# A causal mask taken out of a matmul's spare contraction rows, and constants that load in two parts, in a one-core transformer kernel

## The chip, the cores and the metric

The kernel runs on one core of a Trainium2 chip. The core has a matmul engine (TensorE, PE in the profile, with its weight loads as PEld), VectorE (DVE), ScalarE (ACT), GpSimd (POOL) and SyncE (SP), which only issues transfers here. Times are device microseconds (us) of one execution.

## The reference, cut to what matters

Sixteen sequences of 512 tokens with 128 features go through two "macaron" layers. The second one uses, twice for each sequence, a block with grouped causal attention and a mixture of experts:

```python
q, k = rope(x @ wq), rope(x @ wk)          # 16 query heads, 4 key heads, 8 dims each
scores = einsum('bhqd,bhkd->bhqk', q, repeat(k, 4)) / sqrt(8)
scores = where(causal, scores, -inf)
attn = softmax(scores, axis=-1)
out = einsum('bhqk,bhkd->bhqd', attn, repeat(v, 4)) @ wo
```

Before it stand a routed feed-forward of eight experts (twice) and one causal attention head of 128 dims; between the two blocks stands a linear attention. The change touches the maximum over keys in the grouped attention, and what the kernel does before its first layer.

## The kernel before, in words

The 16 sequences are worked in pairs, as two streams (s = 0 and 1) in 8 turns; turns 1 to 6 are one loop body. A stream's work in a turn is a row of stages: `ffn`, `attn0`, `ffn`, `pre`, `heads`, `moe`, `linear`, `pre`, `heads`, `moe`. Each engine has one program, and `weave` (line 409) sets its order: it merges the ticks of both streams by weights written in a table (`FFN_W`, `HEADS_W` and so on, lines 104 to 122), the same merge for every engine. So the order on an engine is fixed, and an instruction that waits holds up all that stands behind it, of the other stream too.

`pre` projects queries and keys, applies rope, and splits each number into three bf16 parts. SyncE then stacks the parts in partitions by transfers: `Qs` and `Ks` hold 9 products of parts x 8 dims = 72 rows each, of 128 that the matmul contracts over. The queries are written once into rows 0 to 23 (three transfers `Qs<-q_part`, L501), the keys nine times (`Ks<-k_part`, L505), and rows 24 to 71 of `Qs` are two copies of rows 0 to 23 (L511). All but the first three count up the semaphore `stacked`. Three rows at `MAXROW` (96) take the negated maximum later, against rows of ones in `Ks`.

`heads` has, for each of four key groups, a pass for the maxima and then the attention itself. The maxima pass (`mx_unit`, lines 716 and 1287) has 11 units a group, with one, two or four heads each. For a block t of 128 queries TensorE multiplies `Qs` with `Ks` over the (t+1) x 128 keys seen so far (L722), then adds the causal mask to the last 128 columns: a second matmul of the identity with a bf16 table of -1e30 above the diagonal, into the same bank (L724). VectorE reduces the bank to a negated maximum (L1295). That is 64 pairs of matmuls a `heads`, and 32 `heads` in a run. Banks come from a ring of three or four (`take_ring`), so TensorE waits for a reduction of three or four units before. GpSimd splits the maxima in three parts (L994 to L997), TensorE turns them, and a transfer puts them into `Qs`. Then `t_unit` (L762) makes transposed scores, ScalarE the exponentials (L915), GpSimd zeroes what the mask forbids (L1010), and `av_quad` (L776) multiplies with the values.

Before the first stage SyncE loads two sequences and then 31 arrays of constants, all on one queue and one semaphore (`loaded`, L470). VectorE meanwhile fills the unused rows of `Qs`, `Ks` and `Vp` (L1036 to L1047), waits for all constants, and scales weights by the norms' gains (L1048 to L1055); that raises `const_ready`. TensorE waits for it, folds two pairs of weights (L535, L536), and only then begins the first `ffn`, which stream 1 runs alone. GpSimd waits for `const_ready` too.

## Time and profile before

| | us |
|---|---|
| three runs | 3956.62, 3963.4, 3968.62 |
| median | 3963.4 |
| the profiled execution | 3968.11 |
| its span in the trace | 3966.4 |
| mean granted TensorE clock in it | 0.966 of full |

| engine | busy us | share of the span | instructions |
|---|---|---|---|
| TensorE matmul | 3473.6 | 88% | 22079 |
| TensorE weight load | 2066.8 | 52% | 22372 |
| VectorE | 2633.4 | 66% | 7347 |
| ScalarE | 1690.6 | 43% | 3059 |
| GpSimd | 1202.3 | 30% | 2308 |

Busy times are the union of an engine's instructions; a matmul's duration in a row holds its pipeline, so that two matmuls in a row overlap, and what one costs is the distance between starts. Line numbers in rows are those of the kernel before. The span is the trace's own, and the execution's time is 1.7 us longer.

### The profile page before, as it was taken

To read this page: it belongs to the slowest core of one execution; us is meant where nothing else is said; L and a number is where in the kernel's file an instruction comes from. 1 tells how busy PE (TensorE), PEld (TensorE's weight loads), DVE (VectorE), ACT (ScalarE), POOL (GpSimd) and SP (SyncE) were. 2 spreads that over 40 slices of the span, in tenths; PEclk is the share of its full clock that TensorE was granted. 3 is DMA by queue.
4 is the path that set the end of the run, shared out by engine and by line. 5 is a ranking of instruction groups with operands and counts; after the bars stand their busy time and mean duration, and the time that the engine had idled before them with its cause. 6 is when DMAs were issued, how large, how long until landed. Compare 5 with 4: busy or idle time off the path is not lost.

```text
span 3966.4 us, 74013 instructions
## 1 busy us (share of the span) xinstructions
PE 3473.6 (88%) x22079; PEld 2066.8 (52%) x22372; DVE 2633.4 (66%) x7347; ACT 1690.6 (43%) x3059; POOL 1202.3 (30%) x2308
## 2 busy tenths in 40 slices
PE   5788999899988988989889898898988988989897
PEld 3454555545554555545555455554555545555454
DVE  5676666757667576775767756666667675676754
ACT  1335344353443534435434454344443444434534
POOL 0124322242322432234222342223332234223333
PEclk9899999999999999999999999999999999999999
DMA  2000000100001001010010100101001010000000
GB/s 56 19 17 20 19 4 20 24 13 19 9 16 34 2 20 22 2 35 2 20 23 2 35 2 20 22 4 33 4 18 23 11 26 10 12 19 17 17 19 4
DMA packets 54429, 68.77 MB, mean 17 GB/s; under 512 B 6728, under 2 KB 52048, under 8 KB 52368
## 3 DMA queue, kind: packets, MB, share of 16 engines
q1 hardware_dynamic: 52080, 62.10, 7.4%
q8 instruction: 193, 3.16, 0.3%
q14 instruction: 236, 1.93, 0.2%
q10 hardware_dynamic: 1920, 1.57, 0.1%
HBM read 9.13 MB, written 4.19 MB: 3 GB/s over the span
## 4 chain that ended last, share of the span: by engine, by line
PE 66%; DVE 18%; issue 6%; ACT 4%; POOL 3%; DMA 1%; ACTq 1%; SPq 1%; DVEq 0%; POOLq 0%
PE bank L776 8%; PE bank L684 7%; PE bank L678 7%; PE bank L695 6%; PE bank L567 6%; PE bank L762 6%; PE bank L576 6%; PE bank L722 5%; DVE nmax L1295 4%; PE bank L529 2%; PE bank L542 2%; PE bank L724 2%; DVE stats L1060 1%; ACT work L915 1%; DVE XN L1084 1%
## 5 line engine op out<-in xcount | busy, mean ns | idle before, releaser
L1295 DVE TENSOR_REDUCE nmax<-bank 128x1 f32<-128x512 f32 (+3 forms) x1408 | 853.7, 638 | 306.9 <-PE bank L724 288.3
L915 ACT ACTIVATE work<-bank 128x512 f32<-128x512 f32 x1280 | 728.9, 597 | 542.0 <-PE bank L762 401.5
L1010 POOL TENSOR_SCALAR_AFFINE_SELECT work<-work 128x256 f32<-128x256 f32 (+1 forms) x1280 | 462.8, 366 | 1051.2 <-ACT work L915 1037.5
L974 POOL TENSOR_TENSOR work<-work 128x512 f32<-128x512 f32 x384 | 492.0, 1283 | 753.5 <-DVE work L1227 461.9
L722 PE MATMUL bank<-Ks,Qs 128*128 128x128 bf16 (+3 forms) x1937 | 506.4, 306 | 85.7 <-DVE nmax L1295 55.5
L1227 DVE SCALAR_TENSOR_TENSOR work<-work,bank 128x512 f32<-128x512 f32 x384 | 263.3, 686 | 452.2 <-PE bank L684 408.0
L695 PEld LDWEIGHTS bank<-w,work 128*128 128x128 f32 x3072 | 406.0, 195 | 175.9 <-issue 151.8
L762 PE MATMUL bank<-Qs,Ks 128*128 128x256 bf16 (+3 forms) x1930 | 438.1, 302 | 62.7 <-DVE nmax L1295 41.4
L678 PE MATMUL bank<-xT,w 128*128 128x512 f32 x768 | 413.4, 620 | 78.9 <-ACT work L877 78.3
L695 PE MATMUL bank<-w,work 128*128 128x128 f32 x3072 | 412.7, 279 | 6.9 <-POOL work L974 6.9
L684 PE MATMUL bank<-xT,w 128*128 128x512 f32 x768 | 408.4, 614 | 8.4 <-DVE work L1227 7.6
L724 PE MATMUL bank<-causalb,identb 128*128 128x128 bf16 x2048 | 399.4, 223 | 10.7 <-issue 7.0
L776 PE MATMUL bank<-work,Vp 128*32 128x512 f32 (+3 forms) x4096 | 369.8, 457 | 20.9 <-POOL work L1010 16.2
L874 ACT ACTIVATE work<-bank 128x512 f32<-128x512 f32 x384 | 227.5, 592 | 356.9 <-PE bank L678 356.3
L722 PEld LDWEIGHTS bank<-Ks,Qs 128*128 128x128 bf16 x2048 | 205.7, 101 | 296.6 <-DVE nmax L1295 134.9
L946 POOL TENSOR_TENSOR roots<-sums,minus_half 128x4 f32<-128x4 f32 (+1 forms) x128 | 149.2, 1166 | 687.9 <-DVE sums L1068 270.4
L576 PEld LDWEIGHTS bank<-W,work 128*128 128x128 f32 x2048 | 266.9, 192 | 117.6 <-issue 90.0
L824 ACT ACTIVATE work<-bank,b 128x512 f32<-128x512 f32 x256 | 175.9, 687 | 311.0 <-PE bank L567 311.0
L762 PEld LDWEIGHTS bank<-Qs,Ks 128*128 128x128 bf16 x2048 | 161.1, 99 | 245.5 <-DVE nmax L1295 123.1
L1143 DVE SCALAR_TENSOR_TENSOR X<-bank,wroute,X 128x128 f32<-128x128 f32 x960 | 267.0, 343 | 21.5 <-PE bank L576 14.3
L567 PE MATMUL bank<-xT,W 128*128 128x512 f32 x512 | 277.6, 627 | 0.4
L576 PE MATMUL bank<-W,work 128*128 128x128 f32 x2048 | 273.0, 277 | 0.2
(153 smaller groups left out, 4239.1 us busy)
## 6 DMA issues: line engine op xcount, KB each, us to landing
Qs<-Qs SPq DMA_DIRECT2D x64, 384.0 KB
Qs<-q_part SPq DMA_DIRECT2D x96, 128.0 KB
Ks<-k_part SPq DMA_DIRECT2D x288, 32.0 KB
Xin<-in_x SPq DMA_DIRECT2D x16, 256.0 KB, 5.0
out_x<-X SPq DMA_DIRECT2D x16, 256.0 KB, 2.3
w<-in_w SPq DMA_DIRECT2D x3, 768.0 KB
Qs<-nmaxT ACTq DMA_DIRECT2D x128, 12.0 KB
Qs<-Qs SPq DMA_DIRECT2D x32, 48.0 KB
```

Of the source, the lines that this page charges most:

```text
L567: mm(bank[:, S0[s] + e % 2, :], W1[:, e, :], x, start=True, stop=True).then_inc(z_ready[s].sem, 1)
L576: i = mm(bank[:, (Y1, Y0)[d % 2][s], t * P:(t + 1) * P], hT[s][:, d % 2, t * P:(t + 1) * P], W2[:, d, :], start=True, stop=True)
L678: mm(bank[:, S0[s], :], w13[:, 0, e, c * P:(c + 1) * P], x, start=True, stop=True)\
L684: mm(bank[:, S1[s], :], w13[:, 1, e, c * P:(c + 1) * P], x, start=True, stop=True)\
L695: i = mm(bank[:, (Y1, Y0)[e % 2][s], t * P:(t + 1) * P], gT[s][:, u % GR, t * P:(t + 1) * P], w2[:, e, c, :], start=(c == 0 and t == 0), s ...
L722: mm(bank[:, b, c * w:(c + 1) * w], Qs[s][:, g * REP + j, t * P:w], Ks[s][:, g, 0:w], start=True, stop=True)
L724: i = mm(bank[:, b, c * w + t * P:(c + 1) * w], identb[:, :], causalb[:, :], start=False, stop=True, skip_group_check=True)
L762: i = mm(bank[:, b, col:col + (T - q0) * P], Ks[s][:, g, kt * P:(kt + 1) * P], Qs[s][:, g * REP + j, q0 * P:], start=True, stop=True)
L776: i = mm(bank[32 * j:32 * j + 32, AV[s], q0 * P:], Vp[s][:, kt, g, :], E[s][:, (g * TU + u) % RING, col:col + (T - q0) * P], start=(kt == ...
L915: A(E[s][:, m % RING, :], bank[:, ring_bank(("t", (g, u)), s), :], ACT.Exp, scale=float(HD) ** -0.5).then_inc(e_ready[s].sem, 1)
L974: G.tensor_tensor(gT[s][:, u % GR, :], upT[s][:, u % 2, :], h1T[s][:, u % 2, :], ALU.mult)\
L1295: V_.tensor_reduce(nmax[s][:, g % 2, heads[0]:heads[0] + c, t], src, AX_X, ALU.max, negate=True).then_inc(mx_used[s].sem, 1)
```

## The change

Three things are altered.

**The mask.** `MAXROW` moves from 96 to 72, and rows 75 to 117 (43 rows, `MARK` on) of `Qs` and of a new copy of the keys, `Kd`, hold constant marks. Each row serves three neighbouring positions of a 128-block: the marks are powers of two in steps of 2^48, of one sign in the queries and the other in the keys, so that for one row the product is -2^30 or larger in size where the key is later than the query and -2^-18 where it is not. Each unit's matmul is now cut at the diagonal block: columns before it come from `Qs` x `Ks`, where the rows of `Ks` against the marks are zero, and the last 128 columns from `Qs` x `Kd`. The masking matmul is gone; a unit of block t = 0 has only the second part. `Kd`'s 72 key rows are filled by one more transfer in `pre`, which waits for all nine transfers into `Ks` (new semaphore `k_stacked`). The old row for clearing the maxima (99 to 101) moves to 118 to 120.

**The constants.** They load in two lists. Sequence 1, the identity and the seven arrays of the first `ffn` go first, the others after, sequence 0 last. TensorE's keep-warm matmuls and the transpose of the first stage wait for the identity alone, the first `ffn` for `ffn_loaded`, and the first `attn0` for `const_ready`.

**The set-up.** VectorE keeps two small fills and one cast. The fills, the marks and the scaling of weights go to GpSimd, behind its first `pow` (`set_up`). The two weight folds move from the start to the end of the first lone `layer0`.

```diff
-    MAXROW = 96
+    MAXROW = ROWS
+    MARK = MAXROW + PART
+    STEP, STRONG = 48, 30
+    CLEAR = MARK + -(-P // 3)
-    NSTACK = PART * PART + PART
+    NSTACK = PART + 1
+        Kd = pair("Kd", [P, KV, S], BF16)
         @block.sync
-            for stream in (1, 0):
-                sp.dma_start(Xin[stream][:, :, :], x_v[stream]).then_inc(x_loaded[stream].sem, 16)
+            sp.dma_start(Xin[1][:, :, :], x_v[1]).then_inc(x_loaded[1].sem, 16)
+            sp.dma_start(ident[:, :], ins["ident"]).then_inc(ident_loaded.sem, 16)
+            for dst, src in ffn_loads:
+                sp.dma_start(dst, src).then_inc(ffn_loaded.sem, 16)
             for dst, src in loads:
                 sp.dma_start(dst, src).then_inc(loaded.sem, 16)
+            sp.dma_start(Xin[0][:, :, :], x_v[0]).then_inc(x_loaded[0].sem, 16)
+            sp.wait_ge(const_ready.sem, 1)
...
-                        sp.dma_start(Ks[s][r:r + HD, :, :], k_part[s][:, a, :]).then_inc(stacked[s].sem, 16)
+                        sp.dma_start(Ks[s][r:r + HD, :, :], k_part[s][:, a, :]).then_inc(k_stacked[s].sem, 16)
...
                     sp.dma_start(Qs[s][c * QROWS:(c + 1) * QROWS, :, :], Qs[s][0:QROWS, :, :]).then_inc(stacked[s].sem, 16)
+                sp.wait_ge(k_stacked[s].sem, k_stacked[s].at(n, PART * PART * 16))
+                sp.dma_start(Kd[s][0:ROWS, :, :], Ks[s][0:ROWS, :, :]).then_inc(stacked[s].sem, 16)
         @block.tensor
-            pe.wait_ge(loaded.sem, 16 * len(loads))
-            pe.wait_ge(const_ready.sem, 1)
-            mm(bank[:, 0, 0:P], WkT[:, :], WqT[:, :], start=True, stop=True)
-            mm(bank[:, 1, 0:P], WvT[:, :], Wp[:, :], start=True, stop=True).then_inc(fold_pe.sem, 1)
-            pe.wait_ge(fold_ready.sem, 2)
+            pe.wait_ge(warm_ready.sem, 1)
...
                     for c, j in enumerate(heads):
-                        mm(bank[:, b, c * w:(c + 1) * w], Qs[s][:, g * REP + j, t * P:w], Ks[s][:, g, 0:w],
-                           start=True, stop=True)
-                        i = mm(bank[:, b, c * w + t * P:(c + 1) * w], identb[:, :], causalb[:, :],
-                               start=False, stop=True, skip_group_check=True)
+                        q = Qs[s][:, g * REP + j, t * P:w]
+                        if t:
+                            mm(bank[:, b, c * w:c * w + t * P], q, Ks[s][:, g, 0:t * P], start=True, stop=True)
+                        i = mm(bank[:, b, c * w + t * P:(c + 1) * w], q, Kd[s][:, g, t * P:w], start=True, stop=True)
         @block.gpsimd
+            def set_up():
+                for stream in range(2):
+                    own(G.memset(Vp[stream][:, :, :, :], 0.0))
+                    for b in range(2):
+                        own(G.memset(Vp[stream][:, :, b::2, DEN + b:DEN + b + 1], 1.0))
+                marks()
+                pool.wait_ge(loaded.sem, 16 * len(loads))
+                pool.nop(nofuse=True)
+                G.tensor_copy(causalb[:, :], causal[:, :])
+                G.tensor_scalar(mproj[:, :], mproj[:, :], gain[:, 0:1], None, ALU.mult)
+                G.tensor_scalar(gate[:, :], gate[:, :], gain[:, 1:2], None, ALU.mult)
+                G.tensor_scalar(w13[:, :, :, :], w13[:, :, :, :], gain[:, 1:2], None, ALU.mult)\
+                    .then_inc(const_ready.sem, 1)
...
             def ffn(n, f, s, batch):
                 yield from front(f, s, True, False)
+                if s == 1 and f.is_zeroth():
+                    set_up()
                 yield from idle(FFN - FRONT)
```

`marks()` makes three [128, 128] tables with ten `affine_select` and spreads them by six `tensor_copy` over partitions 64 to 127 of `Qs`, `Kd` and `Ks`. Each of its instructions waits for the one before.

The order of instructions shows the first place on TensorE: the end of the first lone `layer0` and the first units of the maxima pass, with the keep-warm matmuls (`zeros`) of the other stream between. Before:

```order
L706 MATMUL bank<-xT,mproj 64x512
L710 MATMUL bank<-mproj,xT 128x32 x4
L542 MATMUL bank<-zeros,identb 128x512 x4
L722 MATMUL bank<-Ks,Qs 128x512
L724 MATMUL bank<-causalb,identb 128x128
L722 MATMUL bank<-Ks,Qs 128x512
L724 MATMUL bank<-causalb,identb 128x128
L722 MATMUL bank<-Ks,Qs 128x512
L724 MATMUL bank<-causalb,identb 128x128
L542 MATMUL bank<-zeros,identb 128x512 x2
```

After (L753 and L754 are the two parts of a unit, L560 and L561 the folds):

```order
L735 MATMUL bank<-xT,mproj 64x512
L739 MATMUL bank<-mproj,xT 128x32 x4
L560 MATMUL bank<-WqT,WkT 128x128
L561 MATMUL bank<-Wp,WvT 128x128
L567 MATMUL bank<-zeros,identb 128x512 x4
L753 MATMUL bank<-Ks,Qs 128x384
L754 MATMUL bank<-Kd,Qs 128x128
L753 MATMUL bank<-Ks,Qs 128x384
L754 MATMUL bank<-Kd,Qs 128x128
L753 MATMUL bank<-Ks,Qs 128x384
L754 MATMUL bank<-Kd,Qs 128x128
L567 MATMUL bank<-zeros,identb 128x512 x2
```

Each pair of 512 and 128 columns has become one of 384 and 128, and the two folds stand here, ahead of the first wait for `stacked`.

On SyncE the second place is the end of a `pre`, with what is queued behind it. Before:

```order
L505 DMA Ks<-k_part 8x4x512 [waits part2_ready_1]
L505 DMA Ks<-k_part 8x4x512 x2
L511 DMA Qs<-Qs 24x8192 [waits q_stacked_1]
L511 DMA Qs<-Qs 24x8192
L485 DMA Xin<-in_x 128x4x128 [waits y_used_1]
L497 DMA Qs<-Qs 3x8192 [waits proj_ready_0]
```

After:

```order
L526 DMA Ks<-k_part 8x4x512 [waits part2_ready_1]
L526 DMA Ks<-k_part 8x4x512 x2
L532 DMA Qs<-Qs 24x8192 [waits q_stacked_1]
L532 DMA Qs<-Qs 24x8192
L534 DMA Kd<-Ks 72x2048 [waits k_stacked_1]
L506 DMA Xin<-in_x 128x4x128 [waits y_used_1]
L518 DMA Qs<-Qs 3x8192 [waits proj_ready_0]
```

The copy into `Kd` stands behind the two copies in `Qs` and ahead of the next sequence's load, and it is the last of the transfers that the maxima pass waits for.

The third place is the set-up. Before, VectorE runs it ahead of its first layer norm (`BN_STATS`):

```order
L1047 MEMSET Vp 128x8 x3
L1049 CAST identb<-ident 128x128 [waits loaded]
L1050 CAST causalb<-causal 128x128
L1052 TENSOR_SCALAR mproj<-mproj,gain 128x224
L1053 TENSOR_SCALAR gate<-gate,gain 128x4
L1054 TENSOR_SCALAR w<-w,gain 128x3072
L1060 BN_STATS stats<-Xin 128x6 [waits x_loaded_1]
```

After, the last part of it is on GpSimd, between its first and its second `pow` (`roots<-sums`):

```order
L990 AFFINE_SELECT ones_rows<-ones_rows 128x128 [waits pool_own]
L995 CAST Qs<-q_mark 64x8192 [waits pool_own] x2
L995 CAST Kd<-k_mark 64x2048 [waits pool_own] x2
L995 CAST Ks<-ones_rows 64x2048 [waits pool_own] x2
L1006 CAST causalb<-causal 128x128 [waits pool_own,loaded]
L1007 TENSOR_SCALAR mproj<-mproj,gain 128x224
L1008 TENSOR_SCALAR gate<-gate,gain 128x4
L1009 TENSOR_SCALAR w<-w,gain 128x3072
L1016 TENSOR_TENSOR roots<-sums,minus_half 128x4 [waits sums_ready_1] x2
```

The second `pow` now stands behind six casts and the scaling of 3300 columns of weights, and `const_ready` with it.

## Rows read from the trace of the kernel before

**Rows 1.** Page, part 1: busy us (share), instructions.
```profile
PE 3473.6 (88%) x22079; PEld 2066.8 (52%) x22372; DVE 2633.4 (66%) x7347; ACT 1690.6 (43%) x3059; POOL 1202.3 (30%) x2308
```

**Rows 2.** Page, part 4: the chain that ended last, by engine and by line.
```profile
PE 66%; DVE 18%; issue 6%; ACT 4%; POOL 3%; DMA 1%; ACTq 1%; SPq 1%; DVEq 0%; POOLq 0%
PE bank L776 8%; PE bank L684 7%; PE bank L678 7%; PE bank L695 6%; PE bank L567 6%; PE bank L762 6%; PE bank L576 6%; PE bank L722 5%; DVE nmax L1295 4%; PE bank L529 2%; PE bank L542 2%; PE bank L724 2%; DVE stats L1060 1%; ACT work L915 1%; DVE XN L1084 1%
```

**Rows 3.** Page, part 5: busy us, mean ns | idle before, releaser.
```profile
L1295 DVE TENSOR_REDUCE nmax<-bank 128x1 f32<-128x512 f32 (+3 forms) x1408 | 853.7, 638 | 306.9 <-PE bank L724 288.3
...
L974 POOL TENSOR_TENSOR work<-work 128x512 f32<-128x512 f32 x384 | 492.0, 1283 | 753.5 <-DVE work L1227 461.9
...
L724 PE MATMUL bank<-causalb,identb 128*128 128x128 bf16 x2048 | 399.4, 223 | 10.7 <-issue 7.0
```

**Rows 4.** Timeline, start us, us: maxima pass at full clock, 142 to 145.
```profile
142.16 0.27 PE L722 MATMUL bank<-Ks,Qs 128*128 128x256 bf16 x1
142.27 0.22 PE L724 MATMUL bank<-causalb,identb 128*128 128x128 bf16 x1
142.27 0.10 PEld L722 LDWEIGHTS bank<-Ks,Qs 128*128 128x128 bf16 x1
142.32 0.27 PE L722 MATMUL bank<-Ks,Qs 128*128 128x256 bf16 x1
```

**Rows 5.** Timeline: the first wait for the stack ends, 131 us.
```profile
131.36 0.61 PE L722 MATMUL bank<-Ks,Qs 128*128 128x512 bf16 x1 [19.41 <-DMA Qs<-Qs]
```

**Rows 6.** Waits: us, times, longest us.
```profile
DVE nmax L1295 <- PE bank L724: 288.3, 404, 11.7
PEld bank L722 <- DVE nmax L1295: 134.9, 200, 1.9
```

**Rows 7.** Windows: busy us by engine, PE clock, DMA share, GB/s.
```profile
605.70:610.90 5.20, 4.09 (x28) 3.03 (x27) 2.90 (x10) 0.60 (x2) 1.27 (x1) 1.00 0.74 151
0.80:9.00 8.20, 0.00 (x0) 0.00 (x0) 6.52 (x5) 1.28 (x1) 0.00 (x0) 1.00 0.69 188
```

**Rows 8.** Timeline: a turn's start, 604 to 615 us.
```profile
604.66 1.55 SPq L511 DMA_DIRECT2D Qs<-Qs  x2
611.76 0.39 PE L722 MATMUL bank<-Ks,Qs 128*128 128x512 bf16 x1 [1.44 <-DMA Qs<-Qs]
...
614.76 1.12 PE L529 MATMUL bank<-ident,XN 128*128 128x128 f32 x4 [1.59 <-DVE XN L1084]
```

**Rows 9.** Timeline: the other two kinds of start, 740 and 1765 us.
```profile
740.29 1.55 SPq L511 DMA_DIRECT2D Qs<-Qs  x2
751.27 0.10 PEld L722 LDWEIGHTS bank<-Ks,Qs 128*128 128x128 bf16 x1
...
1765.11 1.57 SPq L511 DMA_DIRECT2D Qs<-Qs  x2
1773.09 0.10 PEld L722 LDWEIGHTS bank<-Ks,Qs 128*128 128x128 bf16 x1
```

**Rows 10.** Timeline: the first 56 us, before the second layer norm.
```profile
28.42 0.86 DVE L1060 BATCH_NORM_STATS2 stats<-Xin 128x6 f32<-128x128 f32 x4
30.12 1.01 POOL L946 TENSOR_TENSOR roots<-sums,minus_half 128x4 f32<-128x4 f32 x1 [29.61 <-DVE sums L1068]
34.66 1.06 PE L561 MATMUL bank<-Wg,xT 128*128 128x8 f32 x8 [0.69 <-ACT xT L815]
55.10 1.01 POOL L946 TENSOR_TENSOR roots<-sums,minus_half 128x4 f32<-128x4 f32 x1 [23.97 <-DVE sums L1068]
```

**Rows 11.** Groups by shape, GpSimd: busy us, mean ns | idle before.
```profile
L1010 POOL TENSOR_SCALAR_AFFINE_SELECT work<-work 128x256 f32<-128x256 f32 x768 | 312.2, 412 | 482.8 <-ACT work L915 472.5 <-issue 0.2
L1010 POOL TENSOR_SCALAR_AFFINE_SELECT work<-work 128x128 f32<-128x128 f32 x512 | 151.2, 296 | 568.4 <-ACT work L915 564.9 <-issue 1.3
```

**Rows 12.** Timeline: two GpSimd instructions, the second waits for the first.
```profile
146.25 0.20 POOL L994 CAST nparts<-nmax 128x16 bf16<-128x16 f32 x1 [27.01 <-DVE nmax L1295]
146.60 0.23 POOL L995 TENSOR_TENSOR nrest<-nmax,nparts 128x16 f32<-128x16 f32 x1
```

85 lines of the change are left out of this document (55 added, 30 removed).

## The prediction

> **What bounds the kernel now.** I read the engines' busy shares first, then the chain that ended last, then the groups by line, and last the timeline of the few places where the change puts a wait. TensorE is busy for 88% of the span, VectorE for 66% [rows 1]. The reader should see in the chain that this is not one engine at its limit but one engine that is late most of the time: 66% of the chain is TensorE and 18% VectorE, and no line has more than 8% [rows 2]. The masking matmul L724 has 2%, the reduction L1295 4%. So work taken from TensorE is worth something, but only where TensorE is the late one. In the maxima pass the two trade places: VectorE waited 404 times for L724, and TensorE's weight load for a unit waited 200 times for a reduction [rows 6].
>
> **The masking matmul goes.** There are 2048 of them [rows 3]. Their duration (223 ns) holds the pipeline and is not their price. In the timeline a 256-column matmul starts at 142.16, the mask behind it at 142.27 and the next unit at 142.32: 0.11 us for 256 columns and 0.05 for 128, 0.16 for both, so 53 ns for 128 columns. Each of them has a weight load of 0.10 us beside it [rows 4], and the steps stay proportional to the columns, so the loads are hidden. A unit's pair has (t+1) x 128 columns and 128 more; after it has (t+1) x 128 in all, in two matmuls or, for t = 0, one. Each head loses 128 columns whatever its t: 2048 x 0.053 = 109 us of TensorE's time. The cut at the diagonal costs nothing by these rows, as there was a second matmul and a second load before.
>
> How much of the 109 us reaches the end? The chain gives 2% of 3966 us, 79 us, to L724; by rounding 59 to 99 [rows 2]. That is what the path loses if nothing else is late next. What is late next is the reduction: VectorE needs 638 ns a unit [rows 3], which does not change, and TensorE can't run further ahead than the ring of banks. Of 604 waits between the two, in 404 TensorE is the late one [rows 6], 67%. I take 79 x 0.67 = 53 us as the gain. The bounds are 0, if VectorE or the other stream's order takes all, and 109.
>
> The Trainium skill weighs against this. In "TensorE: Matmul & The Clock Gate", section "Back-to-back issue gap", it gives for streams of a weight load and a matmul about 81 ns for each matmul of 128 columns and 131 for 512. By that a matmul pays for being one, not for its columns, and cutting a 512 into 384 and 128 would give back most of what the mask's removal saves. Here the steps are 53 ns for 128 columns and 110 for 256, so the trace does not agree.
>
> **The copy into Kd.** It adds 32 transfers of 72 rows x 4 KB, 288 KB each, behind the two copies in Qs (384 KB each), and the maxima pass can't start before it. The price is how much later `stacked` is complete, L, less the slack at each start. Issued at 604.66, the two copies let the unit start at 611.76, where its wait for them ends: they land 7.1 us after the issue [rows 8]. From 605.7 to 610.9 us they move 151 GB/s at a DMA share of 0.74 [rows 7]; these 5.2 us leave 1.9 for issue and landing. The nine key transfers are issued before, so the wait for them should be over by then, and 288 KB (295 kB) more at 151 GB/s give L = 295 / 151 = 2.0 us. Bounds: 0, if the copy runs beside the others on engines that are idle; and 5, if it only starts when the two have landed, pays the 1.9 us again, and its pieces of 4 KB go slower than theirs of 16 by half (1.9 + 3.0). I take 2.0, as it is issued behind them at once.
>
> The trace's share of 0.74 is 12 of 16 engines. The Trainium skill, "DMA: Bandwidth & Descriptors", section "Queues, rings and completion order", has the reason: a copy is split over the largest count up to 16 that divides its slowest dimension, 12 for 24 rows. By the same rule 72 rows go to 12 too, to the same ones, so that the new copy can't use the idle four and the lower bound of 0 falls.
>
> Slack, by kind of start. (a) The start of a turn, eight times: the first has none, as TensorE waits 19.41 us for these copies alone [rows 5], and 2 us are lost. In the second the first unit has waited 1.44 us for them, but a few matmuls on TensorE waits 1.59 us more for VectorE's normalized input [rows 8], which hides most: 0.4 us lost. The other six look like that one or, in the loop, begin the unit later. I count 1 us for all seven. (b) Stream 0, sixteen times: copies at 740.29, first load of a unit at 751.27, 11.0 us; 3.9 us of slack, nothing lost [rows 9]. (c) Stream 1's second block, eight times: 1765.11 and 1773.09, 8.0 us, a slack of 0.9 us here [rows 9], and the units of the other stream that fill this time get shorter. I count 0.6 us each, 5 in all. Sum 8 us; with L = 0 nothing, with L = 5 about 2 + 3 + 3 x 7 for (a) and (c) at most and 1 to 1.5 x 16 for (b), some 60.
>
> **The first 55 us.** Before, nothing starts until all arrays are in and VectorE has scaled the weights: its first layer norm begins at 28.42, the first `ffn`'s matmul at 34.66, and the second `pow` on GpSimd runs at 55.10 [rows 10]. After, the norm needs only sequence 1 and the identity, 320 KB, which at the 188 GB/s of the first stretch [rows 7] take 1.7 us from 0.8 us on and some 2 us to land: about 4.2. The same 6.2 us lead to the first matmul, 10.4 us, where the 1.4 MB of the first list (7.5 us at that rate, in by about 9) are there. The `ffn` again takes 20.4 us to the second `pow`: due at 30.8 us, 24 us earlier. But GpSimd is in the set-up then. It starts behind the first `pow`, at about 4.2 + 2.7 = 7 us. Its price per column: 256 columns in 412 ns and 128 in 296 give 0.91 ns a column and 180 ns for the instruction; a cast of 16 columns takes 0.20 us, and what waits for it starts 0.15 us behind its end [rows 11, 12]. The casts have 2 x 8192 + 4 x 2048 = 24576 columns, 22.3 us and 1.1 for the instructions; causal table and weights 3428 columns, 3.1 and 0.7; ten selects of 296 ns, 3.0; nine fills, estimated as selects, 3; and 25 hand-overs to itself at 0.15, 3.8. Sum 37 us: it ends at 44 us. So the second `pow` runs at 44 and not at 30.8, and 55 - 44 = 11 us are won. Bounds: nothing but the `ffn` in the way, 24 won; or the rate of GpSimd's two-input operation, 512 columns in 1283 ns [rows 3], 2.15 ns a column beside the fixed 180: the casts 52 us, the weights 7, the end at 81, and 26 us lost. Copy and select have one input like the row I took. The fold of weights moves into the 19 us of waiting for the first copies [rows 5] and costs nothing there; at the start it stood in part of the time from 28.42 to 34.66, so without that wait it would be some 2 us. The load of sequence 0, now last, is first needed when stream 0 begins, behind the first lone `layer0`, long after. VectorE loses its fills, which lay beside the loads anyway.
>
> **Sum.** Profiled execution 3968.1 - 53 - 11 + 8 = 3912. It lies 4.7 us above the median of the three runs, so against 3963.4 the forecast is 3907, 1.4% faster. A difference of 0.3%, 12 us, is about what a measurement tells from none: faster is below 3951.5, slower above 3975.
>
> **The rivals** (times on the scale of the median).
> 1. *VectorE takes most of it.* The units are shorter on TensorE, and it waits for the reductions. For it: 200 waits of that direction already, and both engines busy in the pass. Against: 404 in the other. A third of the chain's share, 26 us, is left: 3963 - 26 - 11 + 8 = 3934.
> 2. *All of it arrives.* Shorter units also let the other stream's work come sooner: 99 us, the upper end of the chain's share, 20 us at the start and the copies nearly hidden at 3: 3847. Against: no engine is late everywhere.
> 3. *GpSimd's set-up is slow*, at two-input rate: 3963 - 53 + 26 + 8 = 3944. For it: GpSimd has never run a wide copy here. Against: the slope of the select.
> 4. *Matmuls cost by count, not by columns*, so that only the quarter with t = 0 saves: 13 us, 3963 - 13 - 11 + 8 = 3947. Against: rows 4. This is the skill's rule above.
> 5. *Slower: the copy into Kd lands late.* If L is 6 us, (b) loses 6 - 3.7 in each of 16, 37 us; (c) 6 - 2 in 8, 32; (a) 6 + 2 x 4.3 + 5 x 2, 25. Together 94: 3963 - 53 - 11 + 94 = 3993. It decides from L = 5 on, where the loss reaches the 64 us gained. For it: 7.1 us pass already for two copies, and it waits for a second semaphore. Against: 151 GB/s.
>
> **How the numbers follow.** Forecast 0.45, rival 1 0.17, rival 2 0.13, rival 3 0.13, rival 4 0.05, rival 5 0.07. The range reaches from near rival 2 to rivals 3 and 4: 3855 to 3952; the forecast's own part is 3885 to 3925. Faster: 0.44 of the forecast, 0.15 + 0.13 + 0.09 + 0.03, together 0.84. Slower by over 0.3%: 0.05 of rival 5 and 0.01 of rival 3, 0.06. The rest, 0.10, is within.
>
> **What the profile after would show.** TensorE's busy time in the pass lower by the mask's group, with 1536 + 2048 matmuls of two lines and steps of 53 ns per 128 columns; if the cut costs, the steps of 384 + 128 columns are above 0.22 us. The second `pow` at 44 us; at 31 the set-up is faster than the select, past 55 it loses. In the waits, TensorE for the copy Kd<-Ks mainly at the starts of turns and of stream 1's second block, 2 us at most; more than 4 us at stream 0's starts would be rival 5. VectorE's waits for the pass falling well below 288 us with TensorE's for the reduction rising above 135 would be rival 1. The forecast is wrong if the total moves by less than 30 us or by more than 80.

## The result and the profile after

The changed kernel takes 3950.2 us (median of 20 runs, 3934.5 to 3967.8), the kernel before, run beside it, 3964.5 (20 runs, 3956.6 to 3985.4): a ratio of 0.996, with a 95% interval of 0.9947 to 0.9974. The forecast was 3907. The direction is right, and the gain is 14 us in place of 57.

The profiled execution took 3945.7 us, its span 3943.8. First the page of the changed kernel: busy times, the chain that ended last by engine and by line, and the groups of the maxima pass (columns as in [rows 1 to 3]).

```profile
PE 3432.8 (87%) x21638; PEld 2036.6 (52%) x21860; DVE 2627.0 (67%) x7331; ACT 1686.8 (43%) x3059; POOL 1238.7 (31%) x2337
...
PE 64%; DVE 19%; issue 6%; ACT 4%; POOL 3%; DMA 2%; SPq 0%; ACTq 0%; DVEq 0%; POOLq 0%; another core or an unknown queue 0%
PE bank L805 8%; PE bank L707 7%; PE bank L713 7%; PE bank L724 6%; PE bank L594 6%; PE bank L603 6%; PE bank L791 5%; DVE nmax L1349 5%; PE bank L753 3%; PE bank L567 2%; PE bank L552 2%; PE bank L754 2%; ACT work L946 2%; DVE stats L1114 1%; DVE XN L1138 1%
...
L1349 DVE TENSOR_REDUCE nmax<-bank 128x1 f32<-128x512 f32 (+3 forms) x1408 | 850.1, 638 | 281.9 <-PE bank L754 261.4
...
L753 PE MATMUL bank<-Ks,Qs 128*128 128x384 bf16 (+2 forms) x1536 | 398.2, 289 | 102.9 <-DVE nmax L1349 57.1
...
L754 PE MATMUL bank<-Kd,Qs 128*128 128x128 bf16 x2048 | 364.3, 228 | 8.8 <-DVE nmax L1349 8.8
```

TensorE's busy time fell by 40.8 us, not by 109 [rows 1], though the masks are all gone. The chain hardly moved: TensorE 64% for 66 [rows 2], VectorE's reduction 5% for 4.

One turn is the best piece to look at, as six of the eight are the same code. Windows of the kernel before, then of the kernel after: us, busy us of each engine (instructions), granted clock, DMA share, GB/s. The last line of each is the third of the loop's turns as a whole; the two above it are its first 20 us and the 20 us behind them.

```profile
1559.29:1579.29 20.00, 17.16 (x73) 10.88 (x74) 13.60 (x24) 7.68 (x14) 5.82 (x6) 0.91 0.23 47
1579.29:1599.29 20.00, 14.53 (x88) 9.37 (x89) 13.03 (x48) 2.66 (x4) 2.18 (x2) 0.91 0.25 60
1559.29:2044.05 484.76, 429.14 (x2760) 257.09 (x2798) 327.32 (x916) 210.96 (x382) 150.30 (x289) 0.98 0.08 17
```

```profile
1540.77:1560.77 20.00, 17.16 (x73) 10.30 (x74) 13.55 (x24) 7.68 (x14) 5.78 (x6) 0.91 0.23 47
1560.77:1580.77 20.00, 12.35 (x68) 8.06 (x68) 10.90 (x42) 1.97 (x3) 2.22 (x2) 0.74 0.32 75
1540.77:2022.31 481.54, 423.18 (x2705) 251.89 (x2734) 326.67 (x916) 210.50 (x382) 150.29 (x289) 0.96 0.09 19
```

A turn has 256 masks, 13.6 us at 53 ns, and became 3.2 us shorter. The granted clock fell from 0.98 to 0.96. TensorE knows two levels here, 2.4 GHz (1.00) and 1.2 (0.50), so 0.91 and 0.74 in the second 20 us are 3.6 and 10.4 us at the lower one. What TensorE did ahead of that is in the timeline of those 20 us, before and then after (start us, us, the idle time before in brackets):

```profile
1580.51 1.16 PE L695 MATMUL bank<-w,work 128*128 128x128 f32 x8 [0.47 <-POOL work L974]
1584.78 1.48 PE L542 MATMUL bank<-zeros,identb 128*128 128x512 bf16 x3 [3.11 <-DMA Qs<-Qs]
```

```profile
1562.04 1.16 PE L724 MATMUL bank<-w,work 128*128 128x128 f32 x8 [0.47 <-POOL work L1046]
1570.18 1.49 PE L567 MATMUL bank<-zeros,identb 128*128 128x512 bf16 x3 [6.98 <-issue]
```

It stood idle for 6.98 us in place of 3.11. Both times it came back at half clock, and in the changed kernel it stayed there longer. The same holds for the whole run: a mean clock of 0.966 over 3966 us is 270 us at the lower level, 0.950 over 3944 us is 394. All 20 runs of the changed kernel lie at 0.943 to 0.954.

The waits of TensorE and of its weight load on VectorE, in the changed kernel (us, times, longest us). L753 and L754 are the maxima pass, L780 the turning of the maxima, L791 the transposed scores:

```profile
PE bank L791 <- DVE nmax L1349: 57.4, 127, 1.3
PE bank L753 <- DVE nmax L1349: 57.1, 71, 2.0
PE bank L780 <- DVE nmax L1349: 44.9, 16, 4.0
...
PE bank L753 <- DMA Kd<-Ks: 27.5, 11, 16.0
...
PEld bank L791 <- DVE nmax L1349: 134.3, 264, 1.6
PEld bank L753 <- DVE nmax L1349: 124.0, 168, 2.2
...
PEld bank L754 <- DVE nmax L1349: 10.9, 8, 1.4
```

And one row of the kernel before, where L762 is the transposed scores:

```profile
PEld bank L762 <- DVE nmax L1295: 123.1, 255, 1.6
```

VectorE's wait for a unit fell only from 288 to 261 us. The weight load's wait for a reduction in the pass is exactly what it was: 124.0 + 10.9 = 134.9 [rows 6]. Behind the pass, at the transposed scores, it rose from 123.1 to 134.3. The sign that rival 1 asked for, above 135 in the pass, isn't there in this kernel. So one has to look at where 109 us of work went when neither engine waits much more for the other.

### The profile page after: what moved, and what is told of

The parts are those of the page before. It is cut to its first block, busy times and chain, and to the rows that moved or that the text cites. A ratio compares the mean times of both kernels' runs of the same rounds, so it can differ in the third digit from the quotient of the medians.

```text
span 3943.8 us, 73148 instructions
## 1 busy us (share of the span) xinstructions
PE 3432.8 (87%) x21638; PEld 2036.6 (52%) x21860; DVE 2627.0 (67%) x7331; ACT 1686.8 (43%) x3059; POOL 1238.7 (31%) x2337
## 4 chain that ended last, share of the span: by engine, by line
PE 64%; DVE 19%; issue 6%; ACT 4%; POOL 3%; DMA 2%; SPq 0%; ACTq 0%; DVEq 0%; POOLq 0%; another core or an unknown queue 0%
PE bank L805 8%; PE bank L707 7%; PE bank L713 7%; PE bank L724 6%; PE bank L594 6%; PE bank L603 6%; PE bank L791 5%; DVE nmax L1349 5%; PE bank L753 3%; PE bank L567 2%; PE bank L552 2%; PE bank L754 2%; ACT work L946 2%; DVE stats L1114 1%; DVE XN L1138 1%
## 5 line engine op out<-in xcount | busy, mean ns | idle before, releaser
L791 PE MATMUL bank<-Qs,Ks 128*128 128x256 bf16 (+3 forms) x1936 | 440.3, 302 | 82.0 <-DVE nmax L1349 57.4
L724 PEld LDWEIGHTS bank<-w,work 128*128 128x128 f32 x3072 | 401.7, 193 | 178.4 <-issue 152.4
L707 PE MATMUL bank<-xT,w 128*128 128x512 f32 x768 | 424.4, 635 | 72.8 <-ACT work L908 71.8
L753 PE MATMUL bank<-Ks,Qs 128*128 128x384 bf16 (+2 forms) x1536 | 398.2, 289 | 102.9 <-DVE nmax L1349 57.1
L713 PE MATMUL bank<-xT,w 128*128 128x512 f32 x768 | 412.0, 619 | 7.0 <-DVE work L1281 6.2
L724 PE MATMUL bank<-w,work 128*128 128x128 f32 x3072 | 407.0, 277 | 8.0 <-POOL work L1046 8.0
L754 PE MATMUL bank<-Kd,Qs 128*128 128x128 bf16 x2048 | 364.3, 228 | 8.8 <-DVE nmax L1349 8.8
L753 PEld LDWEIGHTS bank<-Ks,Qs 128*128 128x128 bf16 x1536 | 155.2, 103 | 293.2 <-DVE nmax L1349 124.0
L791 PEld LDWEIGHTS bank<-Qs,Ks 128*128 128x128 bf16 x2048 | 160.9, 98 | 247.2 <-DVE nmax L1349 134.3
```

The source lines that it names most:

```text
L707: mm(bank[:, S0[s], :], w13[:, 0, e, c * P:(c + 1) * P], x, start=True, stop=True)\
L713: mm(bank[:, S1[s], :], w13[:, 1, e, c * P:(c + 1) * P], x, start=True, stop=True)\
L724: i = mm(bank[:, (Y1, Y0)[e % 2][s], t * P:(t + 1) * P], gT[s][:, u % GR, t * P:(t + 1) * P], w2[:, e, c, :], start=(c == 0 and t == 0), s ...
L753: mm(bank[:, b, c * w:c * w + t * P], q, Ks[s][:, g, 0:t * P], start=True, stop=True)
L791: i = mm(bank[:, b, col:col + (T - q0) * P], Ks[s][:, g, kt * P:(kt + 1) * P], Qs[s][:, g * REP + j, q0 * P:], start=True, stop=True)
```

## Experiments

Each kernel is compared with the kernel before, run beside it; the differences below are between these medians. For the changed kernel it is -14.3 us.

**1. The masks alone** (the kernel before without L724; the signal moves to the matmul that is left, which the cut below doesn't show).

```diff
-                        i = mm(bank[:, b, c * w + t * P:(c + 1) * w], identb[:, :], causalb[:, :],
-                               start=False, stop=True, skip_group_check=True)
```

> The kernel before with the masking matmul L724 left out and nothing else altered (the maxima are then taken over the whole diagonal block, so that part of the computation is missing). It has the saving of 109 us on TensorE alone, without the copy into Kd and without the new start. Theory A (clock): TensorE idles more at the starts of heads, the granted clock falls from 0.966 to about 0.95, and the gain is small, 20 to 30 us: about 3940. Theory B (the copy into Kd took the gain): without it the clock stays near 0.96 and the 53 us of the prediction come out: about 3911. Theory C (VectorE is next late in the pass): a gain of 20 to 40 us with TensorE's waits for the reduction up by as much as its work fell, and the clock hardly lower.

Measured: 3944.7 against 3960.7, -16.0 us; ratio 0.9959 (0.9943 to 0.9974). Of 109 us of TensorE's work 16 arrive, with nothing else changed. The row of its trace that gives the granted clock, and its waits (here L722 is the pass and L760 the transposed scores):

```profile
core 0: 3957.3 us, clock 0.952
```

```profile
DVE nmax L1293 <- PE bank L722: 242.2, 303, 11.5
...
PEld bank L760 <- DVE nmax L1293: 160.8, 281, 1.6
...
PEld bank L722 <- DVE nmax L1293: 148.5, 192, 2.0
```

All seven runs lie at a clock of 0.951 to 0.957, the 18 runs of the kernel before beside them at 0.962 to 0.969. So the fall of the clock comes with the removal itself, not with `Kd` or the new start. Here the signs of rival 1 do show: the weight load waits 148.5 us for a reduction in place of 134.9, at the transposed scores 160.8 in place of 123.1, and VectorE's own wait is 242 in place of 288. Experiment 4 asks whether that is the cause.

**2. The parts of the change.** `c_start` has the new start and the old pass with its masks; `d_nocopy` the change without the copy into `Kd`, so that nothing masks. Its diff against the changed kernel, cut to the two places (the counts of the semaphores follow them):

```diff
-                        i = mm(bank[:, b, c * w + t * P:(c + 1) * w], q, Kd[s][:, g, t * P:w], start=True, stop=True)
+                        i = mm(bank[:, b, c * w + t * P:(c + 1) * w], q, Ks[s][:, g, t * P:w], start=True, stop=True)
...
-                sp.dma_start(Kd[s][0:ROWS, :, :], Ks[s][0:ROWS, :, :]).then_inc(stacked[s].sem, 16)
```

> The changed kernel's start (loads in two lists, set-up on GpSimd) with the old pass: masking matmul in, no copy into Kd. All theories: the start is worth 8 us by the second pow (55.10 before, 46.73 after), so about 3956, with the clock of the kernel before, 0.966. If the start also costs something later, it is 3960 or more.

> The changed kernel without the copy into Kd and without the wait for it: the diagonal part reads Ks instead of Kd, so that the causal mask of the maxima is left out. The difference to the changed kernel is the price of the copy. Theory A: 8 to 15 us of gain, about 3938, and a clock still near 0.95, as the copy adds waiting at few starts. Theory B: 30 us or more, below 3920, and the clock back above 0.96. Theory C: 10 us or less.

Measured: `c_start` 3952.6, -8.1 us, ratio 0.9975 (0.9962 to 0.9988), granted clock 0.964; `d_nocopy` 3943.2, -17.6, ratio 0.9958 (0.9945 to 0.9972), clock 0.948. The start is worth 8 us, the copy costs 3 by these two medians, and 16 + 8 for masks and start, less 3 for the copy, would be 21, where the whole change brought 14: the parts don't quite add up.

**3. The columns put back** (the changed kernel with every L754 issued twice).

```diff
+                        mm(bank[:, b, c * w + t * P:(c + 1) * w], q, Kd[s][:, g, t * P:w], start=True, stop=True)
                         i = mm(bank[:, b, c * w + t * P:(c + 1) * w], q, Kd[s][:, g, t * P:w], start=True, stop=True)
```

> The changed kernel with each diagonal matmul L754 issued twice into the same columns: the result is the same, and TensorE has as many columns and matmuls in the pass as before or more (2048 x 128 columns back). Theory A (clock): the granted clock returns to about 0.965, the work added costs what the clock gives back, and the time stays within 10 us of the changed kernel's 3950. Theory C (VectorE is next late, the clock is beside the point): the added columns lie in TensorE's waits, the time stays too but the clock stays at 0.95. If TensorE's columns were what counts, 3950 + 53 = 4003.

Measured: 3975.5, +14.7 and thus 29 us above the changed kernel; ratio 1.0043 (1.003 to 1.0056), clock 0.962. The clock comes back with the work, as the theory of the clock has it, but the time does not come down: that theory's "within 10 us" missed.

**4. Is it VectorE?** Both kernels with the reduction reading half of each head's columns.

```diff
-                    V_.tensor_reduce(nmax[s][:, g % 2, heads[0]:heads[0] + c, t], src, AX_X, ALU.max,
+                    V_.tensor_reduce(nmax[s][:, g % 2, heads[0]:heads[0] + c, t], src[:, :, 0:w // 2], AX_X, ALU.max,
```

> The changed kernel, with VectorE's reduction of each maxima unit reading only the first half of each head's columns; the maxima are then not the reference's, all other work is kept. It is to be compared with the same edit of the kernel before, run beside it. Theory C (VectorE's reductions, not TensorE, set the pace of the pass once the masks are gone): with the reductions about half as long the saving arrives, so this kernel is 70 us or more faster than the kernel before with the same edit. Theory A (the clock takes the saving back): the difference of the two stays at 10 to 30 us, and the mean granted clock is lower here than there by 0.015 or more. Between 30 and 70 us both have a part.

> The kernel before, with VectorE's reduction of each maxima unit reading only the first half of each head's columns; the maxima are then not the reference's. VectorE's group for the reductions is 898 us of 1408 units; about half of what is not fixed goes, some 350 us of VectorE's busy time. Theory C: before the change VectorE was rarely the late one in the pass, so this kernel gains little, 20 to 60 us against the kernel before, less than the changed kernel gains by the same edit. Theory A: the gain is the same in both kernels within 15 us.

Measured: `e_half_a` 3874.6, -83.8 (0.9774, 0.9758 to 0.979), clocks 0.955 to 0.963; `f_half_b` 3885.9, -72.6 (0.981, 0.9797 to 0.9823), clocks 0.971 to 0.973. In the changed kernel's page the group became 240 ns shorter:

```profile
L1349 DVE TENSOR_REDUCE nmax<-bank 128x1 f32<-128x256 f32 (+3 forms) x1408 | 529.8, 398 | 468.1 <-PE bank L754 451.8
```

VectorE's reductions matter, and by the same 70 us in either kernel (72.6 before, 69.5 after). But with them shortened the change still brings only 11 us. So the length of the reductions is not what took the masks' saving, though TensorE waits for them more often. Theory C fell.

**5. More to keep TensorE busy** at the places that have keep-warm matmuls.

```diff
-    WARM = 2
+    WARM = 3
```

> The changed kernel with three keep-warm matmuls of 512 columns in place of two at each place that has them; their number grows by half, some 380 matmuls or 80 us of TensorE's time at 0.21 us each, much of it where TensorE would wait. Theory A: the mean granted clock comes back to 0.960 or more and the time falls by 5 to 20 us against the changed kernel's 3950. Theory C: the clock may rise, but what is added in columns is paid for in the path: 3950 to 3975.

Measured: 3955.2, -3.2, so 11 us above the changed kernel; ratio 0.999 (0.998 to 1.0), clocks 0.958 to 0.962. The clock rose by 0.01 and the time with it, as theory C had it; the gain of 5 to 20 us that theory A expected is missing. A higher mean clock that is bought with more columns is no gain here.

**6. Is it the schedule?** The turning of the maxima and what follows one tick later; and the merge weight of a tick.

```diff
-    def nmax_tick(g): return MXU * g + MXU + 2
-    def t_tick(g, u): return MXU * g + MXU + 7 + u
+    def nmax_tick(g): return MXU * g + MXU + 3
+    def t_tick(g, u): return MXU * g + MXU + 8 + u
```

```diff
-    HEADS_W = [19.5] + [1.3] * (HEADS - 1)
+    HEADS_W = [19.5] + [1.23] * (HEADS - 1)
```

> The changed kernel with the turning of the negated maxima and all units of transposed scores one tick later in each head group (two numbers of the schedule: 2 to 3 and 7 to 8). Theory L (what is late next is the chain behind a group's last unit: VectorE's reduction, GpSimd's four small steps, TensorE's turning, the transfer into Qs; its length in microseconds is fixed, and shorter units give it less time): in the changed kernel the step from a group's last unit to the turning is 729 ns on average against 466 before; one more tick of some 1.2 us gives that back, 10 to 30 us, 3920 to 3940. Theory E (the wait only stands where the time is lost; another limit stands right behind it): within 8 us of the changed kernel's 3950, or slower.

> The changed kernel with the weight of a tick of heads in the merge of the two streams at 1.23 in place of 1.30. A head block has lost 64 x 53 ns = 3.4 us of TensorE's time in some 50 ticks, 0.07 a tick; with the new weight the other stream gets that much less of its work between two ticks. Theory O (the saving is lost because the fixed merge of both streams was made for longer units): 10 to 30 us faster, 3920 to 3940. Theory E: within 8 us of 3950, or slower.

Measured: `l_later` 4064.1, +100.4, ratio 1.0252 (1.023 to 1.0273); `m_weight` 4031.4, +67.7, ratio 1.0172 (1.015 to 1.0194). Both missed their theory by far. In `l_later` TensorE's idle time before the turning (L780) was 55.6 us instead of 81.5, as meant. But it grew in `moe`, before L707 from 72.8 to 97.1 and before L713 from 7.0 to 31.7, and before the transposed inputs from 32.1 to 52.5. An order shifted by one tick costs 115 us against the changed kernel, seven times what the masks brought. The step of 466 and 729 ns that the expectation of `l_later` starts from doesn't hold either: over all 104 turnings that follow a unit directly, the mean is 751 ns before and 774 after.

**7. The slope of TensorE's time in this pass**, up and down: the mask issued twice in the kernel before (first diff); half the columns of L753 in the changed one (second); and these with half the reductions too.

```diff
+                        mm(bank[:, b, c * w + t * P:(c + 1) * w], identb[:, :], causalb[:, :],
+                               start=False, stop=False, skip_group_check=True)
                         i = mm(bank[:, b, c * w + t * P:(c + 1) * w], identb[:, :], causalb[:, :],
                                start=False, stop=True, skip_group_check=True)
```

```diff
-                            mm(bank[:, b, c * w:c * w + t * P], q, Ks[s][:, g, 0:t * P], start=True, stop=True)
+                            mm(bank[:, b, c * w:c * w + t * P // 2], q, Ks[s][:, g, 0:t * P // 2], start=True, stop=True)
```

> The kernel before with the masking matmul issued twice, 2048 x 53 ns = 109 us more work for TensorE in the pass. It shows the slope in the other direction. Theory S (a small share, 15 to 25%, in either direction): 15 to 30 us slower than the kernel before. If TensorE is the bound as soon as there is more of it (the kernel before stands at the kink): 60 us or more slower. The mean granted clock should be 0.970 or more.

> The changed kernel, in which the matmuls of the maxima pass before the diagonal block have half their columns (192, 128 and 64 in place of 384, 256 and 128); the maxima then also read old contents of the bank. 512 heads' blocks times 384 columns at 163 ns for 384 make 83 us less work for TensorE, VectorE's is unchanged. Theory S (the time that TensorE gives up in the pass arrives by only a small share, whatever is removed, since the units lie beside chains of other engines; the masks gave 16 of 109 us): 10 to 30 us below the changed kernel. Theory M (it was the mask in particular that had cost little): 50 us or more.

> The changed kernel with both halved: TensorE's columns before the diagonal block and the columns that VectorE reduces. Halving VectorE's alone gave 76 us. If VectorE's reductions took the place of the matmuls, removing both gives clearly more than the sum of the single gains, 76 + q + 30 us or more. If the saving of TensorE is lost in the latency of chains and in a lower clock, both gains add up or give less: 76 + q within 15 us, with a mean clock of 0.945 or lower.

Measured: `s_twomask` 4022.0, +62.1, ratio 1.0147 (1.0132 to 1.0162); `q_halfpe` 3954.7, -5.3, ratio 0.9983 (0.9974 to 0.9993); `r_halfboth` 3845.4, -114.6, ratio 0.9703 (0.9688 to 0.9718). The rows with the granted clock, `s_twomask` first, then `q_halfpe`:

```profile
core 0: 4019.4 us, clock 0.971
```

```profile
core 0: 3955.5 us, clock 0.939
```

| TensorE's work in the pass | change of time | granted clock | trace: at full clock | trace: the rest |
|---|---|---|---|---|
| +109 us on the kernel before (`s_twomask`) | +62 | 0.971 | +59 | -6 |
| kernel before | 0 | 0.966 | | |
| -109 (`b_nomask`) | -16 | 0.952 | -49 | +39 |
| +109 on the changed kernel (`a_dup` against it) | +29 | 0.962 | +55 | -28 |
| the changed kernel, and a further -83 (`q_halfpe` against it) | +9 | 0.939 | -16 | +28 |

The last two columns are from the two traces of each row. The weight loads outside the pass come in the same order in all these kernels (18,276 of them), so the differences of their starts can be compared one by one. "At full clock" sums the intervals that lie at 2.4 GHz in both traces, "the rest" those in which at least one of the two ran at 1.2 GHz; the sum of the two is, within 1 us, the difference of the profiled executions, not of the medians.

This is the finding of the study. By the times, upwards 57% of the work arrives, downwards 15%, and further down none. But at full clock there is no such kink at the kernel before: 109 us more or less are worth 49 to 59 us, about half, in either direction. What makes 62 of the one and 16 of the other are the stretches at lower clock, which become 39 us longer when work is taken out and 6 us shorter when it is put in. Further down there is a second limit, as 83 us less bring only 16 at full clock. With the reductions halved the same 83 us bring 31 (3874.6 to 3845.4, each against its kernel before) and 38 at full clock, so that both removals together give 100 us where singly they give 70 and -9: from the changed kernel on, VectorE does hold back what TensorE gives up. My threshold for that, the sum and 30 us more, is reached, by 3 us with the 76 us that I had written down and by 10 with 70. It isn't the whole of it: with halved reductions the masks still bring only the 11 us of experiment 4, start and copy included.

**8. Getting the cost of the new parts back.** First (`j_best`) with nine more transfers from the parts into `Kd`, and GpSimd's set-up in three pieces (`spread` holds the six casts; it is called behind the third pow, the scaling of `w13` behind the second):

```diff
                         sp.dma_start(Ks[s][r:r + HD, :, :], k_part[s][:, a, :]).then_inc(stacked[s].sem, 16)
+                        sp.dma_start(Kd[s][r:r + HD, :, :], k_part[s][:, a, :]).then_inc(stacked[s].sem, 16)
...
-                sp.dma_start(Kd[s][0:ROWS, :, :], Ks[s][0:ROWS, :, :]).then_inc(stacked[s].sem, 16)
...
+            def set_up_late():
...
+                if late.pop() == 1:
+                    own(G.tensor_scalar(w13[:, :, :, :], w13[:, :, :, :], gain[:, 1:2], None, ALU.mult))
+                else:
+                    spread()
```

> The changed kernel with two further edits, made to get back what its new parts cost. The keys' parts go into Kd by nine transfers of their own, each beside the one into Ks, in place of one copy behind the copies in Qs; and GpSimd's set-up is cut in three: the scaling of w13 stands behind its second pow and the six wide casts behind its third. Both theories expect the same: the second pow about 13 us sooner, near 34 us in place of 46.7, and the waits of the first units for Kd gone, about 6 us: some 18 us below the changed kernel, 3932, which is 0.993 of the kernel before. If the clock takes a part of this back too, the start's share still arrives, since it is one piece at one place: 3938 at most.

Measured: 4006.5, +48.1, ratio 1.0132 (1.0118 to 1.0147): slower by 62 us than the changed kernel, where 18 faster was expected. Its timeline says why, SyncE's queue first, then VectorE beside GpSimd:

```profile
115.68 0.69 SPq L527 DMA_DIRECT2D Ks<-k_part  x1
116.41 0.67 SPq L528 DMA_DIRECT2D Kd<-k_part  x1
117.12 0.67 SPq L527 DMA_DIRECT2D Ks<-k_part  x1
```

```profile
34.47 8.65 DVE L1156 TENSOR_SCALAR XN<-X,mv,roots 128x128 f32<-128x128 f32 x4 [1.23 <-POOL roots L1030]
...
34.65 8.07 POOL L1021 TENSOR_SCALAR w<-w,gain 128x3072 f32<-128x3072 f32 x1 [0.17 <-POOL q_mark L1019]
```

A transfer of 32 KB occupies SyncE for 0.71 us from start to start; two of 384 KB took 1.55 [rows 8]. Nine more make 6.4 us, in all 32 blocks and ahead of the copies in `Qs`; TensorE's wait for these is 55.8 us in this kernel. And VectorE's four normalizing instructions last until GpSimd's is through.

Then each alone. `k_start3`: the pieces wait for VectorE's normalized input, and the copy stays as in the change.

```diff
+                wait(normed[s], f, 1)
```

> The changed kernel with GpSimd's set-up cut in three as in the run before, but each late piece now waits until VectorE has written the normalized input of that stage. The copy into Kd stays as it is in the change. In the run before, the second pow stood at 33.4 us, but VectorE's four normalizing instructions behind it took 8.65 us beside GpSimd's scaling of w13 and 14.5 us beside the first two casts. Theory P (these two engines exclude each other there): four such instructions take some 1.1 us again, the pow before the first maxima pass comes at 82 us in place of 94.6, and the kernel is 10 to 14 us below the changed kernel, some 3938. If it is the casts' mere length that delays the stages, the pow stays above 90 us and the time at 3945 to 3952.

Measured: 3938.2, -25.5, ratio 0.9934 (0.9915 to 0.9953), and the pow at 93.5 us. The normalizing took 1.1 us again, but then other instructions of VectorE met the casts; the first and second row are of this kernel, the third is the same instruction in the changed one:

```profile
57.84 3.65 DVE L1181 TENSOR_TENSOR tie<-score,top 128x32 f32<-128x32 f32 x1
...
61.97 6.67 DVE L1184 TENSOR_TENSOR hot<-tie,top 128x32 f32<-128x32 f32 x1
```

```profile
73.94 0.19 DVE L1161 TENSOR_TENSOR tie<-score,top 128x32 f32<-128x32 f32 x1
```

The time is what I expected for an early pow, the pow is not; so this run's gain isn't the start's alone.

`n_kd2`: the copy into `Kd` in two parts, the first in SyncE's gap.

```diff
+                two = 2 * PART * HD
+                sp.wait_ge(k_stacked[s].sem, k_stacked[s].at(n, 2 * PART * 16))
+                sp.dma_start(Kd[s][0:two, :, :], Ks[s][0:two, :, :]).then_inc(stacked[s].sem, 16)
                 sp.wait_ge(q_stacked[s].sem, q_stacked[s].at(n, PART * 16))
...
+                sp.dma_start(Kd[s][two:ROWS, :, :], Ks[s][two:ROWS, :, :]).then_inc(stacked[s].sem, 16)
```

> The changed kernel with the copy into Kd in two parts: 48 of its 72 rows go while SyncE waits for the last rows of queries (2.2 us at the first start), ahead of the two copies in Qs, and the last 24 rows behind them. 192 of the 288 KB leave the end of the row. The copy costs the changed kernel about 7 us by the run without it. If what counts is how much lies behind the copies in Qs, two thirds of this come back: 3945. If the first part holds up the copies in Qs, as nine separate transfers did (one issue takes 0.71 us on SyncE), nothing is won or some us are lost: 3950 to 3960.

Measured: 3934.7, -29.0, ratio 0.9928 (0.9909 to 0.9947). At the second turn's start TensorE's wait is 2.53 us in place of 3.63:

```profile
602.11 0.33 PE L758 MATMUL bank<-Ks,Qs 128*128 128x384 bf16 x1 [2.53 <-DMA Kd<-Ks]
```

It is 15 us faster than the changed kernel and 11 faster than the one with no copy at all. The copy can't explain more than its absence does. Some 10 us between kernels of nearly the same work thus come from something else, perhaps from how stages happen to meet, and I can't name their cause.

`o_best`: both, with the casts behind the routing.

```diff
-                wait(normed[s], f, 1)
+                wait(route_ready[s], n, 1)
```

> The changed kernel with the copy into Kd in two parts, and with GpSimd's set-up in three pieces of which the wide casts now wait until VectorE has done the routing of the second ffn. In the run with the pieces behind the normalized inputs the second pow stood at 31.35 us, but VectorE's small instructions with two inputs in SBUF took 3.65, 6.67 and three times 1.6 us beside the casts in place of 0.19, and the pow before the first maxima pass came at 93.5 us. Theory P (GpSimd and VectorE exclude each other for such instructions): with the casts behind the routing this pow comes at 80 to 84 us, and the kernel is 10 us below the one with the copy in two parts: 3925, 0.990 of the kernel before. If the casts hold VectorE up in any place, the pow stays above 88 and the time at 3932 to 3938.

Measured: 3934.1, -25.9, ratio 0.993 (0.9916 to 0.9943). The casts no longer held VectorE up, and the pow stands at 85.18 (93.48 in `k_start3`, 80 to 84 expected):

```profile
62.42 0.09 POOL L1026 MEMSET q_mark<- 1x1 f32 x1 [8.13 <-DVE wroute L1208]
...
85.18 1.64 POOL L1037 TENSOR_TENSOR roots<-sums,minus_half 128x8 f32<-128x8 f32 x1
```

The first copies are issued at 107.7 us, 9.6 earlier than in `n_kd2`, and none of it is left in the median (six runs, 3913.6 to 3940.5). The 3925 that I expected are missed. This and `n_kd2` are 0.7% below the kernel before, and 0.3 to 0.4% below the changed one.

## Why the prediction was wrong

**The masks: the share that reaches the end.** This is the step that failed: "79 x 0.67 = 53 us as the gain". It measured 16. The 0.67 is a ratio of how often each engine waited, and the lower clock that follows from more idle time was put at nothing. TensorE's price per mask was right. The timeline of the second turn's start in the changed kernel has 0.17 us for 384 columns and 0.05 for 128, at full clock:

```profile
604.60 0.33 PE L753 MATMUL bank<-Ks,Qs 128*128 128x384 bf16 x1 [3.63 <-DMA Kd<-Ks]
604.77 0.22 PE L754 MATMUL bank<-Kd,Qs 128*128 128x128 bf16 x1
604.82 0.33 PE L753 MATMUL bank<-Ks,Qs 128*128 128x384 bf16 x1
604.99 0.22 PE L754 MATMUL bank<-Kd,Qs 128*128 128x128 bf16 x1
```

The pair makes 0.22 us for 512 columns, as much as 4 x 0.053 = 0.21 by [rows 4], and the mask's 0.05 on top is gone; so rival 4 falls, and with it the Trainium skill's 81 ns a matmul ("TensorE: Matmul & The Clock Gate", "Back-to-back issue gap") for this stream.

Two things took the rest, and neither was in the sum.
- *Waits at full clock.* Between the 18,272 weight loads outside the pass that the kernels before and after have in the same order, I took the differences of the starts. In stretches at full clock in both, the intervals with 1750 masks in them shrank by 49.2 us: 28 ns a mask in place of 53. The other intervals at full clock grew by 3.5 us. Over 2048 masks the missing 25 ns are some 50 us. From a unit's last matmul to the next one's start the median is 56 ns in both kernels, and the mean over all 2112 such steps, at either clock, went from 184 to 209: a few long waits. They are not in one place: ahead of the transposed scores the mean went from 195 to 222 ns, from unit to unit from 128 to 156, before the turning of the maxima from 751 to 774. With VectorE's reductions halved in both kernels the same intervals give 25 ns a mask. The share of waits that I took from [rows 6] counts who is late today. It doesn't say how much later the other side is allowed to be, and that was about half the length of a mask.
- *The granted clock.* With the masks alone it fell from 0.966 to 0.952 in the profiled execution, which was the slowest of its seven, and to 0.955 in the median. In that trace TensorE was busy for 344 us at 1.2 GHz, before for 231. Half of the 112 us more, 56 us, is my estimate of what the same work would not have taken at 2.4 GHz. The stretches with lower clock in either trace became 39 us longer, though they lost 276 masks (15 us at full clock) as well; together 54. The runs agree in kind: among the 20 of the changed kernel the time rises by 31 us for each 0.01 that the clock is lower (correlation -0.89), among seven of `b_nomask` by 27. That slope holds together clock and waiting, as an idle TensorE precedes the lower clock (the 6.98 us above), so it splits nothing.

For `b_nomask`, trace against trace, the sum closes: of 109 us, 45 go into waits at full clock (1772 masks at 53 ns are 94, of which 49 arrive), 54 into the stretches with lower clock, and 10 are left; the medians say 16. That both take part is shown. How much of the 54 is the clock itself and how much are waits that bring it on is an estimate, from one trace of each kernel.

**The copy.** Late by L: at the first start the first unit starts 9.69 us behind the issue of the first copy (unit at 126.60, copies at 116.91), in place of 7.07. L is 2.6 us, against 2.0 forecast, and rival 5 (from 5 on) falls, as does the lower bound of 0. The rule of 12 engines for 24 and for 72 rows stands in the Trainium skill, "DMA: Bandwidth & Descriptors", in the section "Why a DMA increments its semaphore by 16 and not by 1", not in the one that the prediction names; the DMA share of 0.70 from 596.9 to 604.6 us, behind the issue of the copy at the second turn, agrees. At the second turn the wait of 1.44 + 1.59 us [rows 8] became 3.63, 0.6 us lost against 0.4. At the third and fourth turn TensorE's idle time in the 25 us behind the issue of the copies grew from 6.8 and 5.5 to 8.0 and 7.7 us, and the clock in them fell from 0.86 and 0.93 to 0.80. That is 1.2 and 2.2 us of waiting, where I had counted 1 us for all seven turns: [rows 8] was the mildest of the three. The waits that the trace puts to `Kd<-Ks` are 11.5 us beside the first. The whole, 3 us by the medians of `d_nocopy` and 15 by those of `n_kd2`, lies on both sides of my 8, so the runs don't settle it.

**The start.** GpSimd's set-up was right within 3 us: the second pow at 46.73 (44 forecast, 55.10 before), so 8.4 us won in place of 11; alone it gave 8.1. Its parts were not. Timeline of GpSimd in the changed kernel:

```profile
5.78 1.01 POOL L1016 TENSOR_TENSOR roots<-sums,minus_half 128x4 f32<-128x4 f32 x1 [5.27 <-DVE sums L1122]
...
14.70 14.15 POOL L995 CAST Qs<-q_mark 64x8192 bf16<-64x8192 f32 x2
...
38.53 8.03 POOL L1009 TENSOR_SCALAR w<-w,gain 128x3072 f32<-128x3072 f32 x1
46.73 1.04 POOL L1016 TENSOR_TENSOR roots<-sums,minus_half 128x4 f32<-128x4 f32 x1 [0.17 <-DVE sums L1122]
```

A cast costs 0.86 ns a column (0.91 forecast), the scaling by a gain 2.6: 8.0 us for `w13`, where I had some 3 from the select's slope. The fills took less. Rival 3's 26 us of loss did not come. What I had not counted is that the set-up holds VectorE up too: one small instruction at 14.87 us lasted 6.89 us, to the end of the first cast, and one at 39.49 us 7.08, to the end of the scaling.

**The rivals.** The measured 3950 lies nearest to the numbers of rivals 4 (3947) and 3 (3944), whose mechanisms the rows above refute: a number alone names no cause. It is luck as well that 3950 lies inside my range of 3855 to 3952, whose upper end stands there for those two rivals. Rival 1 is right in part: its signs are absent in the changed kernel and weak in `b_nomask`, halving the reductions doesn't bring the masks' saving back, and only with a further 83 us taken off does VectorE clearly hold TensorE back (experiment 7). Rival 2 has nothing for it. And the order isn't to be mended by hand: both attempts cost over 80 us against the changed kernel. The mark that I set, wrong if the total moves by less than 30 us, was met.

**Open** is why the lower clock answers so unevenly, 39 us for masks taken out and 6 for masks put in, and which of the waits would have to go for the rest to arrive. It is shown that at full clock waits take about half in either direction (the same 53 ns are worth 28 ns when taken away and 31 when added), and that most of the difference between 62 and 16 us lies in the stretches at lower clock.

## What to carry to other kernels

A share of the chain, and a count of who waits for whom, don't say what a removal brings, and neither does the twin of an edit: the same work doubled cost 62 us here where its removal gave 16. Compare two traces interval by interval, and sort the intervals by clock. Ahead of taking work off the busiest engine, ask for the slack of the second chain in nanoseconds per piece, and put the granted clock into the sum, as an engine that idles more runs part of its remaining work at half speed. A late copy is best cut, so that only its last piece follows the thing that it waits for, and counted in issues of 0.71 us on its queue, not in bytes alone.
